# Leaky sum of the second graph layer: relu on ScalarE and one joined sum on GpSimd in place of a four-step form on VectorE and GpSimd

## The chip, the cores and the metric

## The reference, cut to what matters

Four layers, each a graph block and an expert block, work on 625 nodes with 256 features and 20,000 edges. The change lies in the graph block of the second layer ("l1" in the code), a graph attention with 4 heads:

```python
z = jnp.einsum('nd,hdf->nhf', h, W)
es = jnp.einsum('nhf,hf->nh', z, a_src)
ed = jnp.einsum('nhf,hf->nh', z, a_dst)
e = jax.nn.leaky_relu(es[src] + ed[dst], SLOPE)      # SLOPE = 0.01
e = jnp.where(e == 0.0, NEG, e)                      # NEG = -1000
m = jax.ops.segment_max(e, dst, num_segments=N)
ex = jnp.exp(e - m[dst])
denom = jax.ops.segment_sum(ex, dst, num_segments=N)
out = jax.ops.segment_sum(alpha[:, :, None] * z[src], dst, num_segments=N)   # alpha = ex / denom
```

The kernel has no edge list at this point. It counted how often each (dst, src) pair occurs and keeps `LNC`, the log of the counts, [625 x 625]; a pair without an edge has a hugely negative log. So a dense softmax over all 625 sources of `leaky(es + ed) + LNC` gives the same sums. The third layer ("l2") has 8 heads, slope 0.2 and no -1000 rule.

## The kernel before

The 625 nodes lie as 5 tiles of 125 rows. A unit is one (tile, head) pair: a [125 x 625] block of scores. The second layer has 20 units, the third 40. There is no scheduler: each engine's program is written out by hand in one block, in order, and semaphores join them (`wait_ge`, `then_inc`). An engine that waits holds everything queued behind that wait.

**Before the units** (`gat`): TensorE makes z, and `wide` makes the source terms, one [125 x 625] block for each head, which ScalarE copies to `HT[:, h, :]` (L1165, semaphore `es_done`). VectorE makes the destination terms `ED` (one number for each row and head).

**A unit k of the second layer** passes these steps:

- GpSimd `slope_of`: `SLOPED = 0.01 * (HT + ED)` (L507, semaphore `sloped`).
- VectorE `leaky`: `SC = max(HT + ED, SLOPED)` (L1688, `maxed`), then `ZERO = -1000 where SC == 0` (L1691, `zeros`).
- GpSimd `zeros_added`: `SC = SC + ZERO` (L522, `leaky_done`).
- VectorE `attention`: `SM = SC + LNC` with the row maximum (L1334, `masked`), and its negative `nmx` (L1337, `negmax`).
- ScalarE `exps`: `PR = exp(SM + nmx)` and the row sum (L1050, `prob`).
- TensorE `turn_probs`: five transposes of `PR` (L673, `prob_turned`), into one PSUM area, `G5`.
- ScalarE `copy`: `G5` to `turned_probs` (L1059, `probT`), which frees `G5` for the next turn.
- TensorE `mix`, every second unit: the product with z (L687). A tile is complete after four units; then `copy_mix` (VectorE, L1312), `turn_mix` (TensorE, L696) and `tile` (VectorE, L1316 to L1320, then `add_to_x`, L1711 and L1713).

`SC`, `SLOPED`, `ZERO`, `SM` and `PR` have two buffers each. VectorE runs `leaky(k + 1)` ahead of the maximum of unit k. TensorE issues `keep_warm` matmuls on the identity (L622) between its steps: 48 ahead of the first unit and 2 in each of the later ones. In the profile each counts as two matmuls.

**The third layer** already has another form. ScalarE computes `relu(4 * HT + EDR)` straight into PSUM (L1173, `relued`), where `HT` holds slope times the source term; GpSimd computes `SC = LNC2 + HT` (L551, `source_terms`); VectorE's maximum takes these two. The copy of turned units is VectorE's there (L1343), and `keep_warm` stands only ahead of its first unit (28).

**The first expert stage** ("l0") precedes this layer. In five of its 17 token blocks VectorE also finishes a slice of `LNC2` (L1626 and L1627). At its end GpSimd issues the indirect DMAs that bring the expert rows back (`move_rows`, L539).

## Time and profile before

| What | Value |
|---|---|
| median of 3 runs | 1301.06 us (1296.77 to 1303.55) |
| profiled execution, own time | 1299.66 us |
| its span | 1297.9 us |
| TensorE, matmul busy | 1150.4 us (89%) |
| VectorE busy | 598.3 us (46%) |
| ScalarE busy | 404.0 us (31%) |
| GpSimd busy | 236.1 us (18%) |
| mean granted TensorE clock | 0.91 |

The profile is of one execution. A row of the timeline gives a start in microseconds from the start of the span, a duration, the engine, the line of the kernel, the tiles it writes and reads, and in brackets how long its engine stood idle before it and what ended that. Shares over the whole span are averages over stages with different limits, so the reader has to go to the stage itself. A row of the table by windows gives the window, its length, the busy time (and number of records) of PE, PEld, DVE, ACT and POOL in it, the mean granted TensorE clock, the busy share of the DMA engines and their GB/s. The stages: the attention of the second graph layer lies between 551 and 643 us, that of the third between 852 and 963 us. Idle time of an engine that is not the bottleneck costs nothing.

### The profile page before, as it was taken

What the parts mean: (1) busy time and instruction counts of PE and PEld (TensorE: products, weight loads), DVE (VectorE), ACT (ScalarE), POOL (GpSimd) and SP (SyncE); (2) the same over time, 40 slices, a digit from 0 to 9 for tenths busy, and PEclk for the clock granted to TensorE, in tenths of its full rate; (3) what the DMA queues carried; (4) which work ended last, traced back from release to release, by engine and by line L of the source; (5) the groups of instructions that cost most, each with busy time, mean ns of one, the idle gap of its engine ahead of it and who ended that gap; (6) DMA issues with size and microseconds to landing.
All of it is one profiled execution on the core that took longest, in us unless ns stands there. A gap on an engine that the chain in (4) does not pass through costs nothing.

```text
span 1297.9 us, 21865 instructions
## 1 busy us (share of the span) xinstructions
PE 1150.4 (89%) x7972; PEld 993.7 (77%) x7972; DVE 598.3 (46%) x1774; ACT 404.0 (31%) x961; POOL 236.1 (18%) x202
## 2 busy tenths in 40 slices
PE   9999889999989999676889999776679989899995
PEld 9898566767889999465789999565568767788884
DVE  8998562626442003399651002347762334522223
ACT  0001552726433332133214442165621011122220
POOL 2000300000030003087340003045520010300003
PEclk9999999999989999787779999876669979899998
DMA  6000000000058994000048995000001000567772
GB/s 177 1 1 1 33 2 33 0 0 9 2 202 300 322 319 157 17 1 1 1 168 291 323 326 187 7 1 1 2 1 66 1 17 1 207 237 251 271 262 89
DMA packets 40985, 139.09 MB, mean 107 GB/s; under 512 B 9465, under 2 KB 24057, under 8 KB 29907
## 3 DMA queue, kind: packets, MB, share of 16 engines
q1 hardware_dynamic: 31744, 124.28, 27.3%
q0 software_dynamic: 9168, 13.83, 3.7%
q8 instruction: 46, 0.75, 0.2%
q14 instruction: 27, 0.22, 0.1%
HBM read 125.42 MB, written 12.61 MB: 106 GB/s over the span
## 4 chain that ended last, share of the span: by engine, by line
PE 70%; DVE 16%; POOL 4%; issue 4%; DMA 3%; ACT 2%; SPq 0%; POOLq 0%; DVEq 0%; ACTq 0%
PE PS L878 15%; PE PS L899 11%; PE PS L673 7%; PE PS L622 6%; PE PS L637 6%; PE PS L614 6%; PE PS L687 4%; PE PS L663 3%; POOL VS L539 2%; DVE KT L1688 2%; PE PS L741 2%; DVE WA L1343 2%; DMA slot_results<-row_space 1%; PE PS L826 1%; DVE WB L1334 1%
## 5 line engine op out<-in xcount | busy, mean ns | idle before, releaser
L878 PE MATMUL PS<-XB,WA 128*128 128x128 f32 (+1 forms) x1904 | 237.0, 283 | 3.3 <-ACT XB L1128 1.3
L878 PEld LDWEIGHTS PS<-XB,WA 128*128 128x128 f32 (+1 forms) x1904 | 228.0, 190 | 14.8 <-issue 8.0
L622 PE MATMUL PS<-ident 128*128 128x128 f32 x1236 | 170.3, 301 | 5.3 <-POOL ident L464 2.2
L899 PE MATMUL PS<-WB,HT 128*128 128x256 f32 x748 | 173.5, 382 | 0.0
L622 PEld LDWEIGHTS PS<-ident 128*128 128x128 f32 x1236 | 163.7, 216 | 9.4 <-issue 4.6
L899 PEld LDWEIGHTS PS<-WB,HT 128*128 128x128 f32 x748 | 136.7, 190 | 21.7 <-issue 5.8
L673 PE MATMUL PS<-ident,WB 125*125 125x125 f32 x600 | 110.5, 323 | 37.8 <-DVE WA L1343 24.7
L673 PEld LDWEIGHTS PS<-ident,WB 125*125 125x125 f32 x600 | 89.2, 220 | 55.8 <-issue 47.3
L1143 ACT ACTIVATE HT<-PS,WA 128x128 f32<-128x128 f32 x272 | 85.2, 365 | 144.9 <-PE PS L878 144.9
L1050 ACT ACTIVATE WB<-WB,nmx 125x625 f32<-125x625 f32 x120 | 97.6, 813 | 105.1 <-DVE nmx L1337 75.6
L1636 DVE COPY row_space<-PS 128x256 f32<-128x256 f32 x45 | 19.1, 424 | 240.1 <-PE PS L899 240.1
L637 PE MATMUL PS<-HT 125*125 125x313 f16 x800 | 109.1, 297 | 3.3 <-DVE HT L1269 2.8
L637 PEld LDWEIGHTS PS<-HT 125*125 125x125 f16 x800 | 106.4, 136 | 5.8 <-DVE HT L1269 3.4
L539 POOL DMA_INDIRECT VS<-slot_results,POSL x30 | 37.1, 1235 | 379.8 <-DMA slot_results<-row_space 371.5
L687 PE MATMUL PS<-WA,VS 125*64 125x125 f32 (+1 forms) x1200 | 79.9, 333 | 3.6 <-ACT WA L1059 2.7
L687 PEld LDWEIGHTS PS<-WA,VS 125*64 125x64 f32 (+1 forms) x1200 | 64.3, 154 | 12.2 <-ACT WA L1059 3.4
L1059 ACT ACTIVATE WA<-PS 125x625 f32<-125x625 f32 x80 | 55.2, 690 | 58.6 <-PE PS L673 58.5
L551 POOL TENSOR_TENSOR KT<-LNC,HT 125x625 f32<-125x625 f32 x40 | 55.9, 1401 | 73.2 <-DVE mx L1334 40.8
L1334 DVE CUSTOM_DVE_ANT_0 WB<-PS,LNC 125x625 f32<-125x625 f32 x60 | 48.6, 809 | 43.7 <-PE PS L663 40.5
L1138 ACT ACTIVATE SG<-PS 128x128 f32<-128x128 f32 x102 | 28.3, 277 | 115.4 <-PE PS L878 115.4
L1614 DVE TENSOR_TENSOR HT<-PS,SG 128x128 f32<-128x128 f32 x102 | 29.5, 290 | 70.3 <-ACT SG L1138 70.3
L1268 DVE TENSOR_SCALAR HT<-iota_n,row_space 125x626 f16<-125x626 f16 x160 | 61.4, 383 | 0.7 <-PE PS L637 0.5
(289 smaller groups left out, 1352.6 us busy)
## 6 DMA issues: line engine op xcount, KB each, us to landing
WB<-in_l_w SPq DMA_DIRECT2D x34, 1024.0 KB
WA<-in_l_w SPq DMA_DIRECT2D x17, 1364.0 KB, 6.2
WA<-in_l_w SPq DMA_DIRECT2D x17, 1030.0 KB, 5.3
WA<-in_l_w SPq DMA_DIRECT2D x17, 1028.0 KB, 5.7
WB<-in_l_w SPq DMA_DIRECT2D x17, 640.0 KB
slot_results<-row_space SPq DMA_DIRECT2D x45, 128.0 KB, 5.5
row_space<-slot_rows SPq DMA_DIRECT2D x42, 128.0 KB, 2.1
slot_rows<-KT SPq DMA_DIRECT2D x1, 2176.0 KB, 22.7
```

Of the source, the lines that this page charges most:

```text
L539: pool.indirect_dma_start(VS[:, t, k * D:(k + 1) * D], None, YS, bass.IndirectOffsetOnAxis(ap=POSL[:, t, k:k + 1], axis=0))\
L614: last = pe.matmul(slot[0:rows_out, lo:lo + w], lhs[c], rhs[c][:, lo:lo + w], start=(c == 0), stop=(c == len(lhs) - 1))
L622: pe.matmul(bank, ident[:, :], ident[:, :], start=True, stop=True)
L637: last = pe.matmul(PS[0:R, bank, 0:HALF], OHD[:, n % RING, t * R:(t + 1) * R], OHS[:, n % RING, 0:HALF], start=(b == 0), stop=(b == GROUP ...
L673: last = pe.transpose(G5[0:R, s, 0:R], PR[:, k % 2, s * R:(s + 1) * R], ident[0:R, 0:R])
L687: last = pe.matmul(YT[t % 2][j * dh:(j + 1) * dh, c, :], VS[:, s, h * dh:(h + 1) * dh], turned_probs(g * per + j, per)[:, s, :], start=(s ...
L878: last = pe.matmul(HB[j % 2][0:w, k * SLOTS:(k + 1) * SLOTS], WA[s][:, f * n1 + at:f * n1 + at + w], XB[:, s, f, :], start=(f == 0), stop= ...
L899: last = pe.matmul(YB[:, 0:D], HT[0:w, m, 0:SLOTS], WB[s][0:w, m * D:(m + 1) * D], start=(m == 0), stop=(m == len(hid) - 1))
L1050: act.activation(PR[:, k % 2, :], SM[:, k % 2, :], ACT.Exp, bias=nmx[:, k % 2:k % 2 + 1], accum_out=den[:, t, h:h + 1]).then_inc(prob, 1)
L1143: last = act.activation(HT[:, m, 0:SLOTS], HB[j % 2][:, k * SLOTS:(k + 1) * SLOTS], ACT.Gelu, bias=WA[s][:, 2048 + m:2049 + m])
L1268: v.tensor_scalar(OHD[:, n % RING, :], iota_n[0:R, 0:N + 1], dst_f[:, n:n + 1], None, ALU.is_equal)
L1334: v.tensor_tensor_reduce(SM[:, k % 2, :], first, second, 1.0, FLOOR, ALU.add, ALU.max, mx[:, k % 2:k % 2 + 1]).then_inc(masked, 1)
```

## The change

The scores of the second layer are computed in another form. With a the source term, d the destination term, s = 0.01 and a factor 0.001 (`DOWN`):

leaky(a + d) + LNC = relu((1 - s)(a + d)) + s a + s d + LNC. The term s d is the same along a row and falls out of the softmax.

- ScalarE computes `relu(0.001 * 0.99 * (a + d))` into the PSUM areas `H[0]`, `H[1]`, one unit ahead (`relu`), beside `copy` and `exps`.
- GpSimd computes `SC = LNC + HT[4 + h]`, one instruction for a unit (`log_count_and_source`). `LNC` is scaled by 0.001 once, on VectorE, in the five slices of the first expert stage; `HT[4 + h]` = 0.01 * 0.001 * a is made by four new VectorE instructions ahead of the units (`es_scaled`).
- VectorE computes `MARKED = (HT == -ED) - SC` (`marked`), which marks the sums that are exactly zero, then `SM = 1000 * (relu - MARKED)` with the row maximum.
- `slope_of`, `zeros_added`, `leaky`, `SLOPED` and `ZERO` are gone, and with them the semaphores `sloped`, `zeros`, `maxed`, `leaky_done`.
- `keep_warm` in this layer is the third layer's: 28 ahead of the first unit and none behind. The bank that it used before is now `H[0]`.

```diff
-                pool.wait_ge(es_done, 12)
+                if name == "l1":
+                    pool.wait_ge(es_scaled, 4)
+                else:
+                    pool.wait_ge(es_done, 12)
                 for k in range(T * heads):
                     t, h = divmod(k, heads)
                     if k >= 2:
-                        pool.wait_ge(masked, first + (k - 1))
-                    nc.gpsimd.tensor_tensor(SC[k % 2], lnc[:, t, 0:N], HT[0:R, h, :], ALU.add).then_inc(source_terms, 1)
+                        if name == "l1":
+                            pool.wait_ge(marked, k - 1)
+                        else:
+                            pool.wait_ge(masked, first + (k - 1))
+                    nc.gpsimd.tensor_tensor(SC[k % 2], lnc[:, t, 0:N], HT[0:R, (4 if name == "l1" else 0) + h, :],
+                                            ALU.add).then_inc(source_terms, 1)
...
-            zeros_added()
+            log_count_and_source("l1", LNC)
...
                 for k in range(units + 2):
-                    if heads == 4:
-                        keep_warm(PS[:, 0, 0:128], 48 if k == 0 else 2)
-                    else:
-                        keep_warm(PS[:, 4, 256:384], 28 if k == 0 else 0)
+                    keep_warm(PS[:, 4, 256:384], 28 if k == 0 else 0)
...
                 if relu:
                     relu(0)
-                    for k in range(units):
-                        if k + 1 < units:
-                            relu(k + 1)
-                        exps(k)
-                    return
                 for k in range(units + 2):
-                    if k >= 2:
+                    if relu and k + 1 < units:
+                        relu(k + 1)
+                    if copies and k >= 2:
                         copy(k - 2)
                     if k < units:
                         exps(k)
...
-                        v.tensor_tensor_reduce(SM[:, k % 2, :], first, second, 1.0, FLOOR, ALU.add, ALU.max,
+                        v.tensor_tensor_reduce(SM[:, k % 2, :], first, second, scale, FLOOR, join, ALU.max,
                                                mx[:, k % 2:k % 2 + 1]).then_inc(masked, 1)
...
                         own.step(v.tensor_tensor(LNC2[:, t, 0:N], LNC2[:, t, 0:N], KT[0:R, 0, :], ALU.add))
+                        own.step(v.tensor_scalar(LNC[:, t, 0:N], LNC[:, t, 0:N], DOWN, None, ALU.mult))
...
+                if name == "l1":
+                    for h in range(heads):
+                        dve.wait_ge(es_done, h + 1)
+                        v.tensor_scalar(HT[0:R, 4 + h, :], HT[0:R, h, :], slope * DOWN, None, ALU.mult)\
+                         .then_inc(es_scaled, 1)
+                    own.wait()
...
                 def scores(k, t, h):
+                    dve.wait_ge(source_terms, (0 if name == "l1" else UNITS["l2"] - UNITS["l1"]) + (k + 1))
                     if name == "l1":
-                        if k + 1 < T * heads:
-                            leaky(k + 1)
-                        dve.wait_ge(leaky_done, k + 1)
-                        return SC[k % 2], lnc[:, t, 0:N]
...
+                        if k >= 2:
+                            dve.wait_ge(masked, UNITS[name] + (k - 1))
+                        v.scalar_tensor_tensor(MARKED[k % 2], HT[0:R, h, :], EDN[:, t, h:h + 1], SC[k % 2],
+                                               ALU.is_equal, ALU.subtract).then_inc(marked, 1)
+                        dve.wait_ge(marked, k + 1)
+                    dve.wait_ge(relued, (0 if name == "l1" else UNITS["l2"] - UNITS["l1"]) + (k + 1))
+                    return H[k % 2][0:R, 0:N], MARKED[k % 2] if name == "l1" else SC[k % 2]
```

On VectorE, at units 2 and 3 of this layer, the order before is as follows. ISA is the sum with maximum and, in its second row, the read of that maximum; `waits` names semaphores.

```order
759 L1688 SCALAR_TENSOR_TENSOR KT<-HT,ED,XT 125x625 [waits sloped,leaky_done,masked]
760 L1691 TENSOR_SCALAR QT<-KT 125x625 [waits maxed]
761 L1334 ISA WB,mx<-KT,LNC 125x625 [waits leaky_done,prob]
762 L1334 ISA mx 125x1
763 L1337 TENSOR_SCALAR nmx<-mx 125x1 [waits masked]
764 L1688 SCALAR_TENSOR_TENSOR KT<-HT,ED,XT 125x625 [waits sloped,leaky_done,masked]
```

And with the change, at the same place (XT is now `MARKED`, KT is `SC`, PS the relu in PSUM):

```order
766 L1673 SCALAR_TENSOR_TENSOR XT<-HT,EDN,KT 125x625 [waits masked,source_terms]
767 L1313 ISA WB,mx<-PS,XT 125x625 [waits prob,marked,relued]
768 L1313 ISA mx 125x1
769 L1316 TENSOR_SCALAR nmx<-mx 125x1 [waits masked]
770 L1673 SCALAR_TENSOR_TENSOR XT<-HT,EDN,KT 125x625 [waits masked,source_terms]
```

The step over QT is gone, and of the two [125 x 625] steps left the second reads PSUM.

On ScalarE, at the same units, before:

```order
243 L1050 ACTIVATE WB,den<-WB,nmx 125x625 [waits prob_turned,negmax]
244 L1059 ACTIVATE WA<-PS 125x625 [waits prob_turned]
245 L1050 ACTIVATE WB,den<-WB,nmx 125x625 [waits prob_turned,negmax]
246 L1059 ACTIVATE WA<-PS 125x625 [waits prob_turned]
247 L1050 ACTIVATE WB,den<-WB,nmx 125x625 [waits prob_turned,negmax]
```

And with the change:

```order
249 L1155 ACTIVATE PS<-HT,EDR 125x625 [waits masked]
250 L1043 ACTIVATE WA<-PS 125x625 [waits prob_turned]
251 L1034 ACTIVATE WB,den<-WB,nmx 125x625 [waits prob_turned,negmax]
252 L1155 ACTIVATE PS<-HT,EDR 125x625 [waits masked]
253 L1043 ACTIVATE WA<-PS 125x625 [waits prob_turned]
```

A third instruction, the relu of the next unit, stands ahead of each copy.

On GpSimd, through these units, before:

```order
50 L522 TENSOR_TENSOR KT<-KT,QT 125x625 [waits zeros]
51 L507 TENSOR_SCALAR XT<-HT,ED 125x625 [waits maxed]
52 L522 TENSOR_TENSOR KT<-KT,QT 125x625 [waits zeros]
53 L507 TENSOR_SCALAR XT<-HT,ED 125x625 [waits maxed]
54 L522 TENSOR_TENSOR KT<-KT,QT 125x625 [waits zeros]
```

And with the change, all twenty units and their neighbours:

```order
47 L569 DMA GVS<-in_l_wg 128x2x256
48 L537 TENSOR_TENSOR KT<-LNC,HT 125x625 [waits es_scaled]
49 L537 TENSOR_TENSOR KT<-LNC,HT 125x625
50 L537 TENSOR_TENSOR KT<-LNC,HT 125x625 [waits marked] x18
51 L499 TENSOR_TENSOR RS<-VE,half 125x5 [waits ln_var] x2
```

Two instructions for a unit, each of which waited for VectorE, have become one, which waits for the `MARKED` of two units back.

## Rows read from the trace of the kernel before

**Rows 1.** Table by windows: one stretch of the second graph layer's attention, then the third's.

```profile
604.00:620.00 16.00, 9.82 (x80) 8.64 (x78) 15.59 (x27) 6.02 (x13) 12.50 (x9) 0.71 0.00 2
900.00:920.00 20.00, 13.65 (x122) 11.11 (x118) 15.65 (x39) 12.64 (x24) 10.88 (x9) 0.67 0.00 1
```

**Rows 2.** Timeline: one steady unit of that attention (start us, us, engine, line, what).

```profile
579.63 0.79 DVE L1334 CUSTOM_DVE_ANT_0 WB<-KT,LNC 125x625 f32<-125x625 f32 x1
579.80 1.99 POOL L522 TENSOR_TENSOR KT<-KT,QT 125x625 f32<-125x625 f32 x1 [0.42 <-DVE QT L1691]
...
580.58 1.88 DVE L1688 SCALAR_TENSOR_TENSOR KT<-HT,ED,XT 125x625 f32<-125x625 f32 x1
580.65 0.82 ACT L1050 ACTIVATE WB<-WB,nmx 125x625 f32<-125x625 f32 x1 [2.27 <-DVE nmx L1337]
...
581.47 0.67 ACT L1059 ACTIVATE WA<-PS 125x625 f32<-125x625 f32 x1
...
583.37 0.79 DVE L1334 CUSTOM_DVE_ANT_0 WB<-KT,LNC 125x625 f32<-125x625 f32 x1
```

**Rows 3.** Timeline: the same steps begun while GpSimd stood idle, then GpSimd's sum.

```profile
626.99 0.85 DVE L1688 SCALAR_TENSOR_TENSOR KT<-HT,ED,XT 125x625 f32<-125x625 f32 x1
...
627.88 0.49 DVE L1691 TENSOR_SCALAR QT<-KT 125x625 f32<-125x625 f32 x1
628.28 0.80 DVE L1334 CUSTOM_DVE_ANT_0 WB<-KT,LNC 125x625 f32<-125x625 f32 x1
628.45 2.00 POOL L522 TENSOR_TENSOR KT<-KT,QT 125x625 f32<-125x625 f32 x1 [2.99 <-DVE QT L1691]
```

**Rows 4.** Timeline: GpSimd's join, ScalarE's relu, PSUM max in the third graph layer.

```profile
862.71 1.29 POOL L551 TENSOR_TENSOR KT<-LNC,HT 125x625 f32<-125x625 f32 x1 [3.10 <-DVE mx L1334]
...
863.59 0.80 DVE L1334 CUSTOM_DVE_ANT_0 WB<-PS,KT 125x625 f32<-125x625 f32 x1
...
863.74 0.77 ACT L1173 ACTIVATE PS<-HT,EDR 125x625 f32<-125x625 f32 x1
```

**Rows 5.** Page, part 5: GpSimd's join over all of the third graph layer.

```profile
L551 POOL TENSOR_TENSOR KT<-LNC,HT 125x625 f32<-125x625 f32 x40 | 55.9, 1401 | 73.2 <-DVE mx L1334 40.8
```

**Rows 6.** Timeline: start of the attention, source terms, first and last-but-one scores, output.

```profile
549.84 1.27 ACT L1165 ACTIVATE HT<-PS 125x625 f32<-125x625 f32 x2 [1.97 <-PE PS L614]
...
556.47 0.80 DVE L1334 CUSTOM_DVE_ANT_0 WB<-KT,LNC 125x625 f32<-125x625 f32 x1
...
642.30 0.42 DVE L1711 TENSOR_TENSOR X<-X,SG 125x256 f32<-125x256 f32 x1
```

**Rows 7.** Timeline: one output tile finished on VectorE, first and last instruction.

```profile
632.91 0.17 DVE L1316 TENSOR_SCALAR rden<-den 125x4 f32<-125x4 f32 x1 [0.88 <-PE PS L696]
...
634.24 0.43 DVE L1713 BATCH_NORM_STATS2 ST<-X 125x6 f32<-125x256 f32 x1
```

**Rows 8.** Timeline: TensorE's turn of a unit and mix of two, slow and fast.

```profile
618.63 1.25 PE L673 MATMUL PS<-ident,WB 125*125 125x125 f32 x5
...
627.37 0.71 PE L673 MATMUL PS<-ident,WB 125*125 125x125 f32 x5
...
634.70 2.35 PE L687 MATMUL PS<-WA,VS 125*64 125x125 f32 x20
...
639.09 1.29 PE L687 MATMUL PS<-WA,VS 125*64 125x125 f32 x20 [0.33 <-ACT WA L1059]
```

**Rows 9.** Timeline: TensorE's warming matmuls, before the third layer's attention and after the second's.

```profile
852.59 7.93 PE L622 MATMUL PS<-ident 128*128 128x128 f32 x56 [0.87 <-ACT HT L1165]
...
641.23 5.52 PE L622 MATMUL PS<-ident 128*128 128x128 f32 x48
```

**Rows 10.** Timeline: end of the first expert stage, GpSimd's row moves and VectorE.

```profile
503.98 1.21 POOL L539 DMA_INDIRECT VS<-slot_results,POSL  x1 [0.30 <-issue]
...
505.49 1.44 POOL L539 DMA_INDIRECT VS<-slot_results,POSL  x1 [0.30 <-issue]
...
508.17 0.48 DVE L1577 TENSOR_SCALAR YH<-PS,WSL 128x256 fp32r<-128x256 f32 x1 [1.47 <-PE PS L899]
```

69 lines of the change are left out of this document (19 added, 50 removed).

## The prediction

> **What bounds the kernel now.** I read the page first. TensorE is busy for 89% of the span, but that is an average over stages, and the change touches one stage of about 92 us. So I went to the table by windows. In a steady stretch of the second layer's attention VectorE is busy 15.59 of 16.00 us, ScalarE 6.02 and TensorE 9.82, a good part of that in warming matmuls [rows 1]. VectorE ends every wait there. The timeline says why: the sum with maximum of one unit starts at 579.63 and the next at 583.37, 3.74 us for a unit [rows 2]. From the first score at 556.47 [rows 6] to that of unit 18 at 628.28 [rows 3] there are 18 steps in 71.81 us, 3.99 us each with the work on finished tiles.
>
> The reader should look at durations, not only at order. L1688 takes 0.85 us when GpSimd is idle [rows 3] and 1.88 in the steady unit [rows 2]. There GpSimd's L522 ends at 581.79 (579.80 + 1.99) and L1688 at 582.46, 0.67 us later: it stood until GpSimd was through. The other way round, L522 started at 628.45 while the maximum ran until 629.08, and ended at 630.45, 1.37 us after it [rows 3]. So two-input instructions on SBUF exclude each other on these two engines. The unit of 3.74 us is VectorE's own work plus what it stands still for GpSimd.
>
> **The new loop, part by part.** Four engines can set the new period; I price each for one plain unit.
>
> VectorE alone: `MARKED` has the shape and form of L1688, 0.85 free, plus 0.04 to the next instruction (627.84 to 627.88) [rows 3]. From the start of a maximum to the next instruction behind its `nmx` are 0.95 us (579.63 to 580.58) [rows 2]; the maximum with one input in PSUM costs the same, 0.80 against 0.79 [rows 2, 4]. Sum 1.84 us.
>
> VectorE with GpSimd: the join is priced by the third layer's, 1.29 in one row and 1.40 in the mean of 40 [rows 4, 5]; I take 1.40. It may start once the `MARKED` of two units back is done, 0.08 us later, as L522 starts 0.08 after L1691 ends (628.37 to 628.45) [rows 3]. VectorE asks for its next `MARKED` 0.04 + 0.95 = 0.99 us after the last one, when the join has run 0.91 of 1.40; it is held and ends 0.67 after the join. Loop: 0.08 + 1.40 + 0.67 = **2.15 us**. The maximum doesn't take part: in rows 4 it starts at 863.59 while the join runs (862.71 to 864.00), and neither is longer than alone.
>
> On this the Trainium skill speaks, in SBUF — State Buffer, section "Who interferes with whom": VectorE and GpSimd share a port pair by an exclusive lock, taken by VectorE for two SBUF inputs, and not by an instruction with at most one. The held L1688 agrees with it, and so does the PSUM maximum that overlaps the join.
>
> ScalarE: exp to copy 0.82, copy 0.67 [rows 2], relu 0.77 [rows 4]: 2.26 us for a unit, nothing hidden, since all three are in one queue. That is above 2.15, but ScalarE has no tile work.
>
> Tile work, once in four units: `copy_mix`, about as long as the other 256-column steps (0.42 [rows 6]), fits into the 0.49 that VectorE would be held; the finishing steps run from 632.91 to 634.67, 1.76 us [rows 7], all VectorE's. Four units: VectorE with GpSimd 4 x 2.15 + 1.76 = 10.36, that is 2.59 each; ScalarE 9.04, that is 2.26.
>
> TensorE: a turn takes 1.25 us at the low clock and 0.71 at the high one, a mix for two units 2.35 and 1.29 [rows 8]. Low: 1.25 + 1.18 = 2.43, and with the transposes of a finished tile and the hand-over to the copy (a turn can't start before the copy of the one before is out of `G5`) about 2.7; high about 1.5. The warming matmuls are gone. The third layer has none either and shows a granted clock of 0.67 [rows 1], so about a third of the time high; the second layer had 0.71 with them. I expect near 0.67: TensorE is then sometimes the latest, sometimes not. Between 2.59 (lock) and 2.7 (TensorE, low) I take **2.65 us a unit**.
>
> Start: the last source term is copied at 551.11 [rows 6]. Then 0.08, the last of the new scalings (priced by L1691, 0.49 [rows 3]; the three before it hide in the waits for the source terms), 0.08, and two joins, since the second waits for nothing and goes first: 551.76 + 2.80 = 554.56. `MARKED` of unit 0 is held and ends at 555.23, and the first maximum starts at 555.27, against 556.47 [rows 6]. The 28 warming matmuls took 7.93 us in the third layer [rows 9], so the first turn can't start before about 559.2 (551.11 + 0.15 + 7.93), some 2 us after the first exp. Scores run two units ahead of turns, and TensorE at its high clock (1.5 a unit) catches up; I charge nothing for it.
>
> End: the score of unit 18 starts at 555.27 + 18 x 2.65 = 602.97. From there to the last addition to X (642.72 [rows 6]) it was 14.44 us; I keep it, plus 0.25 since the last unit followed faster before. The layer ends at 617.66 instead of 642.72: **25.1 us gained**.
>
> Beside it: (a) The five scalings of `LNC`, 0.49 each, lie in expert blocks where VectorE waits for TensorE; the tightest wait is 1.47 us [rows 10], so 0.98 is left. Without that cover it would be 2.5 us. But GpSimd's row moves run just there, and one took 1.44 instead of 1.21 beside such VectorE work [rows 10]: 0 to 0.5 us on the chain of moves, I take 0.2. (b) The 24 warming matmuls behind the attention took 5.52 us for 48 records, 0.115 each; from a low clock 0.142 each (7.93 / 56) [rows 9] gives 6.8. Cost 0 to 1.3, I take 0.6. (c) `EDN`, one instruction of 20 columns, hides under the source terms. Nothing else moves, and no DMA.
>
> Sum: 25.1 - 0.8 = 24.3 us. The profiled execution took 1299.66, so 1275.4; it lay 1.4 below the median, so the median of the runs should be 1301.06 - 24.3 = **1276.8 us**.
>
> **Rivals.**
>
> 1. TensorE sets the pace. Without warming matmuls it stays at the low clock all through: 2.85 a unit instead of 2.65, 3.6 us more, and low turns and mix in the tail (2 x 0.54 + 1.06 = 2.1 us): 1282.5. For it: the third layer's 0.67. Against: TensorE is not full there either, 13.65 of 20 us [rows 1].
>
> 2. ScalarE sets the pace. If joins meet `MARKED` seldom, because ScalarE paces VectorE and the join is over before it, a unit costs between 2.26 and 2.45: 0.3 x 18 = 5.4 us less, 1271.4. Against it: four units with tile work are 9.1 us of VectorE even without holds (4 x 1.84 + 1.76), and ScalarE has to wait behind those 1.76 us with two buffers only.
>
> 3. The maximum takes the lock too, in spite of its PSUM input. It would ask first, and the join start after it: 0.04 + 0.79 + 1.40 + 0.67 = 2.90, with tile work 3.34 a unit, 12.4 us more: 1289.2. Against it rows 4, plainly.
>
> 4. Slower than before: the low clock outlives the attention. The expert stage behind it is TensorE's. A turn is 1.76 times as long at the low clock [rows 8], so each microsecond of fast work loses 0.76. The gain of 24.3 is eaten from 32 us of such work on, and 40 us make the kernel 6 us slower than before, 1307. Against: 24 warming matmuls stand between, and 56 records at 0.142 each [rows 9] show that the clock rises within them.
>
> The Trainium skill, in TensorE: Matmul & The Clock Gate, "HAM oscillation", says that a TensorE that idles again and again keeps falling back to 1.2 GHz. It is the rule that speaks against dropping the warming matmuls; by it rival 1 would hold, 1282.5. The 0.67 of the third layer bears out a part of it.
>
> That the change doesn't do what it says would show as L1688's work left in place; the order of instructions excludes it.
>
> **How the numbers follow.** Forecast (2.5 to 2.75 a unit, 1273.5 to 1279.5) 0.53; rival 1 0.23; rival 2 0.13; rival 3 0.05; rival 4 0.03; others, all with a smaller gain, 0.03. The range takes in rivals 1 and 2 with some 3 us for the open terms (tail, clock, run to run): 1268 to 1286. About 0.5%, 6.5 us, is what a measurement of this kernel can tell from no change. Faster by more than that 0.94, within it 0.03, slower 0.03.
>
> **What the profile after would show.** Right: join and `MARKED` alternate, `MARKED` at 1.1 to 1.4 us in plain units and 0.85 behind a finished tile; the maximum at 0.80 beside a join; scores 2.5 to 2.75 us apart; the last addition to X near 617.5; a granted clock near 0.67. Wrong: `MARKED` at 0.85 throughout and ScalarE without idle time (rival 2); turns at 1.25 throughout and exps that wait for TensorE (rival 1); joins of 2 us or more (rival 3); windows behind 620 below the clock of before (rival 4).

## The result, and the profile after

| | kernel before | with the change |
|---|---|---|
| median of the runs | 1298.91 us (1293.97 to 1303.55, 4 runs) | 1266.82 us (1264.05 to 1267.91, 4 runs) |
| ratio | | 0.975, 95% interval 0.9707 to 0.9793 |
| profiled execution, own time | 1299.66 us | 1267.87 us |
| its span | 1297.9 us | 1265.6 us |

The kernel is 32.1 us faster by the medians, where 24.3 had been forecast; 1266.82 lies 1.2 us below the range of the prediction. A later comparison of the same change gave a little less (1299.72 against 1268.84, 30.9 us), so the gain is some 31 to 32 us, and the forecast of it was 7 to 8 us too small. The forecast time itself, 1276.8 us, is 10.0 above the measured one: 7.8 by the gain, and 2.15 because the kernel before had a median of 1301.06 in the runs from which it was reckoned and has 1298.91 here.

The steady part of the second layer's attention, by the timeline (start us, us, engine, line, what, and idle time before it):

```profile
564.10 0.88 DVE L1673 SCALAR_TENSOR_TENSOR XT<-HT,EDN,KT 125x625 f32<-125x625 f32 x1
...
565.06 1.51 POOL L537 TENSOR_TENSOR KT<-LNC,HT 125x625 f32<-125x625 f32 x1 [0.75 <-DVE XT L1673]
565.21 0.81 DVE L1313 CUSTOM_DVE_ANT_0 WB<-PS,XT 125x625 f32<-125x625 f32 x1 [0.23 <-DVE XT L1673]
565.60 0.81 ACT L1034 ACTIVATE WB<-WB,nmx 125x625 f32<-125x625 f32 x1
...
566.14 1.10 DVE L1673 SCALAR_TENSOR_TENSOR XT<-HT,EDN,KT 125x625 f32<-125x625 f32 x1
...
566.39 0.78 ACT L1155 ACTIVATE PS<-HT,EDR 125x625 f32<-125x625 f32 x1
...
567.10 0.68 ACT L1043 ACTIVATE WA<-PS 125x625 f32<-125x625 f32 x1
567.33 1.29 POOL L537 TENSOR_TENSOR KT<-LNC,HT 125x625 f32<-125x625 f32 x1 [0.75 <-DVE XT L1673]
567.47 0.81 DVE L1313 CUSTOM_DVE_ANT_0 WB<-PS,XT 125x625 f32<-125x625 f32 x1 [0.23 <-DVE XT L1673]
567.67 0.81 ACT L1034 ACTIVATE WB<-WB,nmx 125x625 f32<-125x625 f32 x1
```

This answers to [rows 2]. `MARKED` (L1673) and the join (L537) alternate. The join begins 0.08 us after a `MARKED` ends (564.98 to 565.06) and takes 1.51 or 1.29; the next `MARKED` ends 0.67 after the join (566.57 to 567.24). The maximum (L1313) runs beside the join and takes 0.81 as ever. The maxima are 565.21 and 567.47, 2.26 us apart, where before there were 3.74. With a join of 1.29 us they are 2.03 or 2.04 apart.

ScalarE's row tells more: exp starts at 565.60, relu 0.79 later, copy 0.71 after that, the next exp 0.57 later (567.67). That is 2.07 us for the three from start to start, while their durations sum to 2.27.

VectorE's own work for a plain unit can be read here as well. From the start of a maximum to the next `MARKED` are 0.93 us (565.21 to 566.14), `MARKED` takes 0.87 in such a unit where nothing holds it (that is read from the run with half a join), and the maximum follows 0.23 behind it: 2.03 us. With a join of 1.29 us the ring, 2.04, is hardly longer than that.

TensorE in three stretches of that attention, by the table by windows (window, its length, busy us and records of PE, PEld, DVE, ACT, POOL, then the mean granted clock):

```profile
556.00:572.00 16.00, 12.06 (x109) 10.17 (x107) 13.93 (x31) 14.35 (x29) 10.03 (x8) 0.89 0.01 2
572.00:588.00 16.00, 9.34 (x98) 7.72 (x97) 14.38 (x35) 13.48 (x26) 8.32 (x6) 1.00 0.01 2
588.00:604.00 16.00, 10.88 (x92) 9.22 (x93) 12.40 (x32) 11.10 (x22) 4.08 (x3) 0.81 0.00 1
```

Against [rows 1], VectorE is no longer busy all the time, ScalarE has become as busy as VectorE, and TensorE, with no warming matmuls, was granted 0.81 to 1.00 and not the 0.67 of the third layer.

The end of the stage:

```profile
601.23 2.21 PE L674 MATMUL PS<-WA,VS 125*64 125x125 f32 x20
...
603.37 1.41 PE L660 MATMUL PS<-ident,WB 125*125 125x125 f32 x5
...
605.56 1.29 PE L674 MATMUL PS<-WA,VS 125*64 125x125 f32 x20 [0.78 <-ACT WA L1043]
...
608.77 0.43 DVE L1687 TENSOR_TENSOR X<-X,SG 125x256 f32<-125x256 f32 x1
```

Where the time went. The stage is cut here at four landmarks: the end of the last source term's copy, the first score, the score of unit 18, and the end of the last addition to X.

| piece | before | after | gain | forecast |
|---|---|---|---|---|
| source terms copied | 551.11 | 548.04 | 3.07 | -0.2 |
| to the first score | 5.36 | 4.27 | 1.09 | 1.20 |
| 18 steps of the scores | 71.81 (3.989 each) | 44.53 (2.474 each) | 27.28 | 24.11 |
| score 18 to the last addition | 14.44 | 12.36 | 2.08 | -0.25 |
| from there to the end of the own time | 656.94 | 658.67 | -1.73 | -0.6 |
| all of the own time | 1299.66 | 1267.87 | 31.79 | 24.3 |

The 18 steps of the profile after: 12 plain units, 2.03 to 2.27 apart and 2.15 in the mean; three that take the copy of a finished mix, 2.34 to 2.36; and three with the finishing of a tile, 3.99, 3.76 and 3.97. Summed: 25.77 + 7.04 + 11.72 = 44.53.

### The profile page after: what moved, and what is told of

Read it like the earlier page. It is cut to its first block, busy times and chain, and to the rows that moved or that the text cites. A ratio compares the mean times of both kernels' runs of the same rounds, so it can differ in the third digit from the quotient of the medians.

```text
span 1265.6 us, 21624 instructions
## 1 busy us (share of the span) xinstructions
PE 1130.0 (89%) x7848; PEld 973.7 (77%) x7848; DVE 571.4 (45%) x1764; ACT 416.4 (33%) x981; POOL 199.3 (16%) x182
## 4 chain that ended last, share of the span: by engine, by line
PE 73%; DVE 13%; POOL 3%; ACT 3%; DMA 3%; issue 3%; POOLq 0%; SPq 0%; DVEq 0%; ACTq 0%
PE PS L862 16%; PE PS L883 12%; PE PS L660 7%; PE PS L609 7%; PE PS L624 6%; PE PS L601 6%; PE PS L674 5%; PE PS L650 3%; POOL VS L519 3%; PE PS L725 2%; DVE WA L1322 2%; DMA slot_results<-row_space 1%; PE PS L772 1%; PE PS L906 1%; PE PS L810 1%
## 5 line engine op out<-in xcount | busy, mean ns | idle before, releaser
L609 PE MATMUL PS<-ident 128*128 128x128 f32 x1112 | 151.5, 303 | 5.3 <-POOL ident L464 2.2
L609 PEld LDWEIGHTS PS<-ident 128*128 128x128 f32 x1112 | 147.8, 218 | 6.9 <-issue 2.2
L537 POOL TENSOR_TENSOR KT<-LNC,HT 125x625 f32<-125x625 f32 x60 | 83.8, 1399 | 100.9 <-DVE mx L1313 43.1
L1313 DVE CUSTOM_DVE_ANT_0 WB<-PS,LNC 125x625 f32<-125x625 f32 x60 | 48.6, 809 | 43.7 <-PE PS L650 40.4
```

The costliest lines, as they stand in the source:

```text
L537: nc.gpsimd.tensor_tensor(SC[k % 2], lnc[:, t, 0:N], HT[0:R, (4 if name == "l1" else 0) + h, :], ALU.add).then_inc(source_terms, 1)
L609: pe.matmul(bank, ident[:, :], ident[:, :], start=True, stop=True)
```

## The experiments

The theory: the pace is the ring of `MARKED` and join, two instructions that never run beside one another, and nothing else costs. The rivals: ScalarE's three passes; TensorE and its clock, in the steps or the tail; the two buffers for the join. "Stage" below is from the last source term's copy to the last addition to X, 61.16 us in the profile after.

### The change once more

To see how far two executions of one kernel differ, the changed kernel was run again as it is.

> The changed kernel once more, to see which differences repeat. Read from its profile: A, the end of the last source-term copy (548.04 in the first profile of the changed kernel, 551.11 before); L, from there to the last addition to X (61.15; before 91.61); P, mean step between the maxima (2.47 over the first 18). If the 3.07 us ahead of the attention are chance (when a DMA lands at the end of the first expert stage), A moves by 1 us or more between profiles while L stays within 0.5 of 61.15. If they belong to the change, A stays within 0.5 of 548.0 in every kernel that has the change.

1268.84 us (1266.27 to 1271.66), ratio 0.9763 (0.9735 to 0.9792). The step was 2.473 us, the start 4.26, but the tail 10.86 instead of 12.36, the stage 59.64, which is 1.5 less and not within the 0.5 expected. The last copy of a source term ended at 549.03 instead of 548.04, and in the other kernels with the change at 545.89 to 550.73, so the time ahead of the attention differs by chance. The rows that answer to the four above, of this execution:

```profile
602.21 1.29 PE L674 MATMUL PS<-WA,VS 125*64 125x125 f32 x20
...
603.43 0.81 PE L660 MATMUL PS<-ident,WB 125*125 125x125 f32 x5
```

The mix took 1.29 where it had taken 2.21, the turn 0.81 for 1.41: together 1.52 us, and the tails differ by 1.50. So the tail of this kernel is a chain on TensorE, and its length goes by the clock granted there; the pace in the middle doesn't. From 573 to 589 this execution was granted 0.71 and the one above 1.00 from 572 to 588, with the same steps.

### Warming matmuls put back

```diff
                     keep_warm(PS[:, 4, 256:384], 28 if k == 0 else 0)
+                    if heads == 4 and 2 <= k < units and k % 4 != 1:
+                        keep_warm(PS[:, 4 + (k - 2) // 4 % 2, 256:384], 3)
```

> The changed kernel with warming matmuls again inside the loop: 3 behind the turn in three of four units (2.25 for a unit, against 2 before the change). Theory 1, the loop of VectorE and GpSimd sets the pace and the tail wants a fast TensorE: step stays 2.45 to 2.5, L 60 to 62, time within 2 us of the changed kernel; the granted clock may rise. Theory 2, the warming matmuls stood in TensorE's way and their absence gave the extra gain: 4.5 records of 0.115 to 0.21 us for a unit are 0.5 to 0.95 us on TensorE; with turn and mix at the low clock that is 3.4 a unit, so L grows by 5 us or more.

1269.11 us, 0.9765 (0.9737 to 0.9792); step 2.547, stage 61.63, clock 0.89, 1.00 and 0.89 in three stretches of 16 us. It isn't faster than the change without them, nor was the clock of the steps higher (0.90 against 0.91), so this run tells what the matmuls cost and not what more clock would give. Rival 1 is settled by the runs at a lower clock. The step lies above the 2.45 to 2.5 expected, and the reason shows that TensorE is not far off. One step took 3.30 us instead of 2.26:

```profile
563.97 0.69 ACT L1045 ACTIVATE WA<-PS 125x625 f32<-125x625 f32 x1 [1.49 <-PE PS L660]
...
566.32 0.81 DVE L1315 CUSTOM_DVE_ANT_0 WB<-PS,XT 125x625 f32<-125x625 f32 x1 [1.26 <-ACT PS L1157]
```

ScalarE's copy waited 1.49 us for a turn, behind a mix of 1.70 us; the relu stands behind that copy in the same queue, and the maximum waited 1.26 us for the relu.

### No MARKED

This kernel leaves out the rule that a sum of exactly zero counts as -1000. Absent edges stay pushed down, by the `LNC` in the join.

```diff
-                            pool.wait_ge(marked, k - 1)
+                            pool.wait_ge(masked, first + (k - 1))
...
-                        v.scalar_tensor_tensor(MARKED[k % 2], HT[0:R, h, :], EDN[:, t, h:h + 1], SC[k % 2],
-                                               ALU.is_equal, ALU.subtract).then_inc(marked, 1)
...
-                    return H[k % 2][0:R, 0:N], MARKED[k % 2] if name == "l1" else SC[k % 2]
+                    return H[k % 2][0:R, 0:N], SC[k % 2]
...
-                    attention(UNITS[name], TILES[name], heads, scores, finish, False, ALU.subtract, 1000.0)
+                    attention(UNITS[name], TILES[name], heads, scores, finish, False, ALU.add, 1000.0)
```

> The changed kernel without MARKED (the rule that a sum of exactly zero counts as -1000 is left out): the maximum takes the relu and GpSimd's join directly. VectorE then has 1.05 us for a unit, 1.49 with its share of tile work, and takes no two-input instruction on SBUF in the loop. Theory 1, the VectorE and GpSimd loop (2.15 for a plain unit, plus 1.76 for each finished tile) sets the pace: the next bound is ScalarE, whose three instructions start 2.07 apart where it is never idle, and the tile work hides behind it: step 2.07 to 2.15 instead of 2.47, L 6 to 7.5 us shorter, time 6 to 7 us less. Theory 2, ScalarE or TensorE sets the pace already: L within 1.5 us of 61.

1262.08 us, 0.970 (0.9673 to 0.9728); step 2.294, start 2.30, tail 9.93, stage 53.53. In plain units the scores are 2.08 us apart, as ScalarE's 2.07 has it, and VectorE waits for the relu:

```profile
557.34 0.81 DVE L1313 CUSTOM_DVE_ANT_0 WB<-PS,KT 125x625 f32<-125x625 f32 x1 [0.50 <-ACT PS L1155]
...
562.30 0.81 DVE L1313 CUSTOM_DVE_ANT_0 WB<-PS,KT 125x625 f32<-125x625 f32 x1 [3.96 <-ACT PS L1155]
...
564.38 0.81 DVE L1313 CUSTOM_DVE_ANT_0 WB<-PS,KT 125x625 f32<-125x625 f32 x1 [1.07 <-ACT PS L1155]
...
566.46 0.81 DVE L1313 CUSTOM_DVE_ANT_0 WB<-PS,KT 125x625 f32<-125x625 f32 x1 [1.07 <-ACT PS L1155]
```

The mean, above the 2.07 to 2.15 expected, is held up by one stall of 3.96 us. ScalarE's copy of the first unit stood there for the first turn, which came only at 559.21, behind the warming matmuls. Whether that is all, a later run tells.

### Half a join

```diff
+                    cols = 313 if name == "l1" else N
+                    nc.gpsimd.tensor_tensor(SC[k % 2][:, 0:cols], lnc[:, t, 0:cols],
+                                            HT[0:R, (4 if name == "l1" else 0) + h, 0:cols],
```

> The changed kernel with GpSimd's join over only 313 of the 625 columns (the rest of each row keeps old values, so the attention's weights are wrong). The join falls from 1.40 to about 0.75 us. Theory 1a, VectorE is held by the join: the hold (MARKED 0.99 on average) goes, MARKED is 0.86 throughout, and VectorE alone is 2.01 for a plain unit: 2.07 by ScalarE: step about 2.37, L 1.5 to 2.5 us shorter. Theory 1b, VectorE's own instructions are nearly all of it: L within 1 us. Theory 2, GpSimd's path is the bound in itself (join, hand-over, MARKED in a ring): plain unit 0.08 + 0.75 + 0.67 = 1.5, no more than VectorE's own 2.01, so the same 1.5 to 2.5 us: the run bounds what the lock costs, not who else is late.

1264.34 us, 0.973 (0.9702 to 0.9758); step 2.369, start 3.05, tail 10.85, stage 56.55. The join took 0.79 us in the mean (793 ns), and the loop by it, 0.08 + 0.79 + 0.67 = 1.54, is far below both ScalarE's and VectorE's own. Of the 12 plain units eight came 2.00 to 2.04 us apart, which is VectorE's own work (0.93 + 0.87 + 0.23), three 2.07 or 2.08, as ScalarE's passes have it, and one 2.14; the mean is 2.05. So all that the join's full length costs is 0.1 us a unit, and 1.2 at the start, where two joins stand one behind the other. The ring is the latest, but VectorE alone and ScalarE are close behind it.

### A longer share for GpSimd

```diff
+        SPARE = sb("SPARE", [R, 256])
...
+                    if name == "l1":
+                        own.step(nc.gpsimd.tensor_tensor(SPARE[:, :], lnc[:, t, 0:256], HT[0:R, 4 + h, 0:256], ALU.add))
+                        own.wait()
```

> The changed kernel with a second, shorter sum on GpSimd ahead of each join of the second graph layer (256 of the 625 columns, into a buffer that nobody reads). Theory: the pace is the ring MARKED, join, MARKED, so what is added to GpSimd's share is added to every unit. The join of half a row took about 0.80 us in the trace of the half join, so 256 columns should take 0.6 to 0.7 us, with 0.05 to 0.1 us between two of GpSimd's own: the mean step between scores goes from 2.47 to 3.1 to 3.25 us, the stage gets 12 to 15 us longer. Rival, ScalarE's three passes set the pace and the join has slack behind them: GpSimd was idle for about 0.85 us of each unit, so the step stays below 2.65 us and the stage within 3 us.

1278.04 us (1276.54 to 1279.98), 0.9863 (0.984 to 0.9886): 9 to 11 us slower than the change. Step 3.031, stage 71.98, 10.8 us longer. GpSimd idled for 0.75 us of a unit in the changed kernel, and adding 0.68 us (680 ns in the mean) to it nevertheless cost 0.56 a unit in the mean, so that idle time was no slack. The theory holds; the size fell short of the 3.1 to 3.25 expected, and the rows say why:

```profile
563.02 0.73 POOL L539 TENSOR_TENSOR SPARE<-LNC,HT 125x256 f32<-125x256 f32 x1
563.09 1.33 DVE L1677 SCALAR_TENSOR_TENSOR XT<-HT,EDN,KT 125x625 f32<-125x625 f32 x1 [0.18 <-POOL KT L541]
563.83 1.96 POOL L541 TENSOR_TENSOR KT<-LNC,HT 125x625 f32<-125x625 f32 x1
564.64 0.81 DVE L1317 CUSTOM_DVE_ANT_0 WB<-PS,XT 125x625 f32<-125x625 f32 x1 [0.23 <-ACT PS L1159]
```

`MARKED` (L1677) takes its turn between GpSimd's two instructions: it ends 0.67 after the short one (563.75 to 564.42), and the full join, begun at 563.83, ends at 565.79, 1.37 after `MARKED`. That 1.37 is also what [rows 3] showed behind a VectorE instruction. Each stands still for the other, in either order.

### A third buffer for the join

```diff
+        SC3 = SC + [QT[0:R, 0, :]]
...
+                    if name == "l1" and k >= 3:
+                        pool.wait_ge(marked, k - 2)
...
-                            pool.wait_ge(marked, k - 1)
+                            pass
...
-                    nc.gpsimd.tensor_tensor(SC[k % 2], lnc[:, t, 0:N], HT[0:R, (4 if name == "l1" else 0) + h, :],
+                    nc.gpsimd.tensor_tensor(SC3[k % 3] if name == "l1" else SC[k % 2], lnc[:, t, 0:N], HT[0:R, (4 if name == "l1" else 0) + h, :],
...
-                        v.scalar_tensor_tensor(MARKED[k % 2], HT[0:R, h, :], EDN[:, t, h:h + 1], SC[k % 2],
+                        v.scalar_tensor_tensor(MARKED[k % 2], HT[0:R, h, :], EDN[:, t, h:h + 1], SC3[k % 3],
```

> The changed kernel with a third buffer for the join's output, so that the join of unit k waits for MARKED of unit k-3 and not of unit k-2. Theory: a join and a MARKED of another unit do not run beside one another at all (MARKED ends 0.67 us after the join whatever it waits for), so plain units stay 2.04 to 2.26 us apart; only behind the tile work, where GpSimd can now be a unit ahead, is something won: 0 to 1.2 us per tile, the mean step 2.3 to 2.47 us, the stage 0 to 3 us shorter. Rival, the ring was one of buffers alone and both engines could work side by side: then ScalarE's 2.07 us per unit is what is left and plain units come 2.07 us apart, while MARKED ends before a join that began earlier has ended.

1269.77 us, 0.9789 (0.9765 to 0.9814); step 2.524, stage 60.51. No gain. This run also settles whether `MARKED` waits for its data or for the engine beside it:

```profile
572.32 1.52 POOL L540 TENSOR_TENSOR QT<-LNC,HT 125x625 f32<-125x625 f32 x1 [1.05 <-DVE XT L1676]
...
573.40 1.10 DVE L1676 SCALAR_TENSOR_TENSOR XT<-HT,EDN,KT 125x625 f32<-125x625 f32 x1
```

This `MARKED` reads a `SC` in KT that an earlier join had filled; the join that runs is writing QT, for a later unit. It still ends 0.66 us after that join. So it isn't the hand-over that costs, but that the two don't run side by side, and a buffer more can't change it. The gain that I expected behind a tile didn't come either: with all three buffers full GpSimd can begin only when a `MARKED` has freed one. The units with tile work took 3.75, 3.99 and 3.68 us here, and with the extra join ahead of the first units the first step took 3.28 instead of 2.03.

### Fewer warming matmuls at the start

```diff
-                    keep_warm(PS[:, 4, 256:384], 28 if k == 0 else 0)
+                    keep_warm(PS[:, 4, 256:384], (8 if heads == 4 else 28) if k == 0 else 0)
```

> The changed kernel with 8 rounds of warming matmuls ahead of the first turn of the second graph layer in place of 28, so that the first turn need not wait behind them. Theory: the first scores wait for GpSimd's ring, and the first turn is at most two units late, so the stage gets 0 to 1.5 us shorter with steps of 2.45 to 2.5 us. Rival, the warming carries the clock of the whole stage: the granted clock falls to 0.67 or lower, the turns and mixes get longer, the step rises to 2.65 us or more and the tail from 12.4 to 14 us, together 4 us or more slower.

1267.14 us, 0.977 (0.9747 to 0.9792); step 2.471, tail 11.72, stage 60.44. No difference that can be told. This is the strictest look at TensorE's clock:

```profile
556.00:572.00 16.00, 11.25 (x88) 9.43 (x90) 14.14 (x30) 14.38 (x28) 9.80 (x8) 0.70 0.01 2
```

The granted clock was 0.70 in the stretch where the changed kernel was given 0.89, and the step is the same to 0.003 us.

### No MARKED, and the short warming

```diff
-                    keep_warm(PS[:, 4, 256:384], 28 if k == 0 else 0)
+                    keep_warm(PS[:, 4, 256:384], (8 if heads == 4 else 28) if k == 0 else 0)
```

(on top of the kernel without `MARKED`)

> The kernel without MARKED (the pass that pushes absent edges down is left out and the maximum reads the join directly, so absent edges are not masked), and with 8 rounds of warming matmuls ahead of the first turn in place of 28. Theory: without MARKED the pace is ScalarE's three passes, 2.07 us from start to start; the 2.29 us measured with 28 rounds held one stall of 3.96 us behind those matmuls, so with 8 rounds the mean step is 2.07 to 2.15 us and the stage 2 to 4 us shorter than the 53.53 us measured with 28. Rival, the joins that lengthen VectorE's tile work (1.3 to 1.5 us for one of its small operations) set 2.29 us: the step stays above 2.22 us.

1258.84 us, 0.9709 (0.9678 to 0.974); step 2.186, stage 51.58, 1.95 us shorter than with 28 rounds, just under the 2 to 4 expected. (The expectation says that absent edges are not masked; what is left out is the rule for zero, as above.) The stall of 3.96 us was real and is gone. But the step isn't quite at 2.07 to 2.15. Two things are in the way. First, two steps took 2.25 and 2.85 instead of 2.08, behind a turn of 1.38 and a mix of 2.18 at the low clock. In the second of them ScalarE's copy waited 0.68 us for a turn, and the maximum for the relu behind that copy:

```profile
560.51 0.69 ACT L1043 ACTIVATE WA<-PS 125x625 f32<-125x625 f32 x1 [0.68 <-PE PS L660]
...
562.85 0.81 DVE L1313 CUSTOM_DVE_ANT_0 WB<-PS,KT 125x625 f32<-125x625 f32 x1 [1.84 <-ACT PS L1155]
```

Second, the rival had a share, though less than the step above 2.22 that it asked for:

```profile
567.90 1.50 POOL L537 TENSOR_TENSOR KT<-LNC,HT 125x625 f32<-125x625 f32 x1 [0.79 <-DVE mx L1313]
567.93 1.50 DVE L1295 TENSOR_SCALAR rden<-den 125x4 f32<-125x4 f32 x1
```

This scaling of four columns takes 0.17 us alone and here 1.50: it has one input, in SBUF, and stood still for the join all the same. How the 0.04 to 0.12 us a unit divide between the two was not measured by a run.

### The kernel before without its warming matmuls

```diff
-                    if heads == 4:
-                        keep_warm(PS[:, 0, 0:128], 48 if k == 0 else 2)
-                    else:
-                        keep_warm(PS[:, 4, 256:384], 28 if k == 0 else 0)
+                    keep_warm(PS[:, 4, 256:384], 28 if k == 0 else 0)
```

> The kernel before with only its warming matmuls of the second graph layer changed to those of the changed kernel (28 rounds ahead of the first unit, none in the units). Theory: the warming is worth nothing on either side, since TensorE is not late in either: steps stay at 3.99 us within 0.05, the stage within 1.5 us of 91.6, the time within 2 us of the kernel before. Rival, dropping it is part of the gain (or of a loss that the rewriting hid): the stage changes by over 3 us in either direction, with a granted clock other than 0.79.

1298.24 us against 1297.68, ratio 1.0004 (0.9984 to 1.0025). The step is 3.988, to 0.001 that of before, at granted clocks of 0.56 to 0.76 in four stretches of 16 us. The stage is 89.82, 1.8 us shorter and a little outside the 1.5 that I gave it; all of it is in the tail, 12.69 for 14.44. Most of that is warming matmuls that stand in the way of the turns. Of the kernel before:

```profile
632.66 1.06 PE L622 MATMUL PS<-ident 128*128 128x128 f32 x4
633.52 1.25 PE L673 MATMUL PS<-ident,WB 125*125 125x125 f32 x5
```

The turn began 0.86 us after the warming matmuls ahead of it had begun. From the transposes of a finished tile (L696) to this turn were 1.44 us with them and 0.59 without; the next turn had 0.61 us of them ahead of it. Some 0.4 us of the 1.75 is not theirs: the mix behind this turn took 2.35 before and 1.97 without them, by the clock.

### Earlier joins

The joins of the first heads start as soon as their own scaled source term is there; this kernel has the short warming too.

```diff
-                if name == "l1":
-                    pool.wait_ge(es_scaled, 4)
-                else:
+                if name != "l1":
                     pool.wait_ge(es_done, 12)
                 for k in range(T * heads):
                     t, h = divmod(k, heads)
+                    if name == "l1" and k < heads:
+                        pool.wait_ge(es_scaled, k + 1)
```

> The changed kernel in which GpSimd starts the join of head k as soon as the scaled source term of head k is there, where it now waits for all four, with 8 rounds of warming matmuls in place of 28. Theory: the first score comes at 4.26 us behind the last source-term copy because scaling and the first join follow one another there; with the joins of heads 0 and 1 done by then, the first score comes 1.5 to 2.5 us behind that copy, steps stay at 2.47 us, and the stage is 2 to 3 us shorter, so the kernel some 0.2 per cent faster. Rival, ScalarE's first exponent or the first turn sets the start: the first score moves but the last addition does not, no change of time.

1265.68 us (1263.6 to 1270.87, 5 runs), 0.9766 (0.9739 to 0.9792). The first score came 1.73 us behind the last source term's copy, 2.5 earlier than in the changed kernel, and the stage is 58.41 long. But the mean step rose to 2.546, since one step became 3.54 instead of 2.34:

```profile
564.32 2.35 PE L674 MATMUL PS<-WA,VS 125*64 125x125 f32 x20
...
566.71 0.42 DVE L1291 COPY XB<-PS 128x250 f32<-128x250 f32 x1 [1.11 <-PE PS L674]
```

VectorE waits there for the mix at TensorE's low clock. In this kernel, unlike the change, that clock reaches into the steps. The stage is 1.2 to 2.8 us shorter than in the two executions of the changed kernel. The time can't tell it from them.

### Earlier joins and the third buffer

This kernel is the last one with the third buffer as well:

```diff
+        SC3 = SC + [QT[0:R, 0, :]]
...
-                        pool.wait_ge(es_scaled, k + 1)
+                        pool.wait_ge(es_scaled, (1, 2, 4, 4)[k])
+                    if name == "l1" and k >= 3:
+                        pool.wait_ge(marked, k - 2)
...
-                            pool.wait_ge(marked, k - 1)
+                            pass
...
```

(and `SC3[k % 3]` in the join and in `MARKED`, as above)

> The early start of the joins (head by head), 8 rounds of warming and the third buffer together. Theory: the first score 1.7 us behind the last source-term copy as with the early start alone, steps of 2.3 to 2.5 us, the last addition 56 to 58.5 us behind that copy where the changed kernel took 59.6 to 61.2 us; the time 2 to 4 us below the changed kernel's. Rival, a join that runs ahead takes VectorE's passes at worse moments (the small operations of the tile work take 1.3 us beside a join): steps of 2.5 us or more, no gain over the changed kernel.

1265.28 us (1262.4 to 1271.62, 6 runs), 0.9764 (0.9736 to 0.9791); first score at 1.73, step 2.599, stage 59.36. The rival's numbers were right: the early start is given back in the steps, 2.26 us over 18 of them. Its reason covers half: the first step took 3.28 us, with a `MARKED` of 2.13 beside a join that ran ahead. The other half is one step of 3.57 instead of 2.34, in which VectorE waited 1.15 us for a mix of 2.29 at the low clock. No version was found that is measurably faster than the change and computes the same.

All of them in one table (granted clock: from the first score to that of unit 18, and from there to the last addition to X):

| kernel | median us | first score | step | tail | stage | clock |
|---|---|---|---|---|---|---|
| before (profile) | 1298.91 | 5.36 | 3.989 | 14.44 | 91.61 | 0.81, 0.76 |
| before, no warming | 1298.24 | 5.35 | 3.988 | 12.69 | 89.82 | 0.69, 0.73 |
| the change | 1266.82 | 4.27 | 2.474 | 12.36 | 61.16 | 0.91, 0.86 |
| the change again | 1268.84 | 4.26 | 2.473 | 10.86 | 59.64 | 0.88, 1.00 |
| warming put back | 1269.11 | 4.26 | 2.547 | 11.53 | 61.63 | 0.90, 1.00 |
| short warming | 1267.14 | 4.25 | 2.471 | 11.72 | 60.44 | 0.76, 0.88 |
| third buffer | 1269.77 | 4.25 | 2.524 | 10.83 | 60.51 | 0.89, 1.00 |
| earlier joins | 1265.68 | 1.73 | 2.546 | 10.85 | 58.41 | 0.70, 1.00 |
| earlier, third buffer | 1265.28 | 1.73 | 2.599 | 10.84 | 59.36 | 0.73, 1.00 |
| more join | 1278.04 | 4.39 | 3.031 | 13.03 | 71.98 | 0.80, 0.74 |
| half a join | 1264.34 | 3.05 | 2.369 | 10.85 | 56.55 | 0.91, 1.00 |
| no MARKED | 1262.08 | 2.30 | 2.294 | 9.93 | 53.53 | 0.98, 1.00 |
| no MARKED, short | 1258.84 | 2.30 | 2.186 | 9.93 | 51.58 | 0.91, 1.00 |

The tails of the five kernels that have the loop of the change, no warming matmuls in it and a clock of 1.00 in the tail are 10.83 to 10.86; with the same tail work at 0.88 and 0.86 it is 11.72 and 12.36. With warming matmuls in the loop and a clock of 1.00 it is 11.53.

## Why the prediction was right or wrong

**The ring of a plain unit: right.** 0.08 + 1.40 + 0.67 = 2.15 was forecast and the 12 plain units have 2.147 in the mean. The longer share for GpSimd, the half join and the third buffer bear out both the mechanism and that it is the latest by a small margin only. That the mean came out to a hundredth holds some luck: the join takes either 1.29 or 1.51 us, half of them each, and I carried the mean over from the third layer without knowing what chooses. `MARKED` at 0.88 to 1.10 lay lower than my 1.1 to 1.4: it is held for less because it asks later, 0.23 us lying between its end and the maximum where I had 0.04. That makes VectorE alone 2.03 instead of 1.84, and the ring no longer. Against 2.15 that leaves 0.12 us to spare, which is what the next two terms turn on.

**The tile work: the term that failed.** Its size came out right: the three units with it average 3.91, that is 1.76 above 2.15. Two differences cancel there. The work itself took 1.76 to 1.98 us (1.90 in the mean), since its first scaling was held by a join, and `MARKED` behind it was not held (0.85), which gives back the 0.12. But I charged it in every fourth of 18 steps, 4.5 times, where three finished tiles fall between the first score and that of unit 18: mixes lag the scores and the last two tiles are finished in the tail. That is 1.5 x 1.76 = 2.6 us too much. In the other direction, the copy of a mix was to be free and cost 0.20 us in each of its three units, 0.6 in all. I had set its 0.42 against the 0.49 that `MARKED` would stand held, but `MARKED` needs its own 0.85 after that: by my own terms only 2.15 - 1.84 = 0.31 was to spare. Measured, the copy puts `MARKED` off by 0.32, and 2.03 + 0.32 = 2.35 is VectorE alone. Built from the parts as measured, 18 x 2.15 + 3 x 1.76 + 3 x 0.20 = 44.6, against 44.53.

**The allowance for TensorE: wrong.** The step from 2.59 to 2.65, 1.1 us, was charged for turns at the low clock. In the steps of the change VectorE and GpSimd never wait for TensorE, directly or through ScalarE: 2.471 at a mean clock of 0.76 and 2.474 at 0.91, and every maximum begins 0.22 to 0.24 behind its `MARKED`. It is luck in part. ScalarE did wait for turns there (up to 0.91 us, and 1.47 with the short warming), and in four close relatives a step was stretched, by 0.8 to 1.2 us, when a mix fell into a stretch at the low clock (warming put back, both early starts, no `MARKED` with the short warming). The granted clock that I read off the third layer, 0.67, did not carry over either; it was 0.81 to 1.00 in the profile after and 0.71 to 1.00 when the change ran again. The rule named "HAM oscillation" in the Trainium skill, TensorE: Matmul & The Clock Gate, foresees a fallback to 1.2 GHz with TensorE idling again and again. The fallbacks are in the rows (turns of 1.41 and mixes of 2.21), but they didn't last, and in this kernel they cost something in the tail only. The three errors are 2.6 + 1.1 - 0.6 = 3.1 of the 3.17 us by which the steps were shorter than forecast.

**The tail: wrong.** I kept it at 14.44 + 0.25, and it was 12.36, and 10.86 in the other execution. Two causes, both measured. The kernel before had warming matmuls in the way of the last turns: without them its own tail was 12.69, some 1.4 us of that by their absence and 0.4 by the clock; and the change with warming matmuls put back has 11.53 where it has 10.86 without, both at a clock of 1.00. And the tail is a chain on TensorE that follows the granted clock, 1.5 us between the two executions of the same kernel. I gave the warming matmuls that went away no price in the tail, where nothing hides them.

**The start: right**, 4.27 against 4.16. The first turn came at 557.12, behind the warming matmuls, as expected; it delayed nothing here, as the run with 8 rounds shows, but it stopped the kernel without `MARKED` for 3.96 us.

**Beside the stage.** The warming behind the attention was charged 0.6 us and cost nothing: 5.52 us for 48 records in both kernels (from 607.70 after the change). The scalings of `LNC` were hidden as forecast: 0.48 us, with 1.26 of waiting for TensorE left behind it, the row moves around them 1.20 to 1.37. The source terms were ready 3.07 us earlier, which no term explains. It isn't the change: up to the fourth row in which VectorE aggregates norm statistics (343.52 before, 344.99 after) nothing had been won, and from there to the first row move, a stretch that moves expert rows by DMA, the profile of before took 157.38 us, the kernel before without warming 153.79, and the eleven profiles of kernels with the change 152.5 to 156.6. The profile of before that I reasoned from was simply slow there. Behind the stage 1.73 us went the other way; that part was 656.4 and 656.9 us in the two profiles without the change and 655.0 to 661.2 in the eleven with it. So of the 7.5 us between 24.3 and 31.79, 5.4 stand in the stage, 0.8 are the charges beside it that weren't due, and 1.3 (3.07 less 1.73) are a difference between executions that the change doesn't explain.

**The rivals.** TensorE's pace, rival 1, is refuted as the pace of a unit by three runs with a lower clock and the same step (the change again, the short warming, before without warming); single steps are another matter, as said above. Rival 2, 1271.4, came nearest, but by a wrong reason. ScalarE's pace was put at 2.26 by summing durations; from start to start it is 2.07. So it doesn't set the pace, the ring does, but by 0.08 us only, and by 0.12 over VectorE alone: that is why half a join won as little as 0.1 a unit. The maximum as holder of the lock, rival 3, is excluded by its 0.81 us beside each join; and behind the stage the granted clock in three stretches was 1.00, 0.74 and 0.94 where at the same places of the kernel before it was 0.99, 0.73 and 0.87, so rival 4 has nothing either.

**The range** reached down to 1268 because I let rival 2 end it and gave the tail and the clock 3 us in all. The tail alone was 2 to 4 us better than my value, and I had put no lower end on it.

## What to carry to other kernels

Where two engines exclude one another, write the loop as a ring, end to start and end to end; what is to spare for a third piece of work is the ring less the engine's own sum, not the time for which it stands held; idle time of the one engine in such a ring is not slack, and another buffer doesn't open it. Charge work that comes once in several units by counting where it falls between the landmarks of the sum, not by its average rate: the lag of the pipeline moves some of it into the tail. Price the tail from its own chain, and an engine's queue from start to start, since durations in a row overlap.

## What the runs showed of the hardware that I had not expected

- The same join of 125 x 625 in fp32 takes 1.29 or 1.51 us, and the periods of the loop follow it exactly (2.04 and 2.26). What chooses between the two is open; no run was made for it.
- A VectorE scaling with a single input stood still for a join: 0.17 us alone for 125 x 4, and 1.50 beside one. My sentence on what doesn't take the lock was too wide. The Trainium skill, SBUF — State Buffer, "Who interferes with whom", excepts an instruction with one input only outside the two-port modes, and counts `tensor_scalar` among those that can enter them; the trace agrees. In the changed kernel it costs little, since these scalings lie mostly behind the join (0.17 to 0.47). How it came to be 1.29 or 1.50 without `MARKED` is in the rows above: there it begins with the join.
- A waiting instruction gets its turn even when the other engine's next one follows 0.08 us behind: `MARKED` went in between two GpSimd sums.
- ScalarE's records overlap when its instructions are queued without a wait: 0.81, 0.78 and 0.68 us long, 2.07 for the three.
- The granted clock of the same kernel in the same stretch was 1.00 in one execution and 0.71 in another, with equal steps and a tail that differed by 1.5 us.
